# Last three macros of a graph attention layer in another order: exponentials of macro 49 ahead of the next `el`, macro 50 summed in two parts

## The chip, the cores and the metric

The kernel runs on one core of one Trainium2 chip. The metric is device time in microseconds (us) from the start of the launch to its end, as a median of several runs; lower is better. Beside it stands one profiled execution, whose trace gives every instruction's time.

## The reference

One layer of graph attention over 6250 nodes and 100000 edges (sorted by destination), 8 heads of 16, then a residual and a layer norm. Cut to what matters:

```python
hf = x @ W_fc;  h = hf.reshape(N, H, D)
el = einsum('nhd,hd->nh', h, attn_l);  er = einsum('nhd,hd->nh', h, attn_r)
e = leaky_relu(el[src] + er[dst], 0.2)
ex = exp(e - segment_max(e, dst)[dst])
a = ex / segment_sum(ex, dst)[dst]
gat = segment_sum(a[:, :, None] * h[src], dst) + bias
h_e = segment_sum(edge_attr @ W_e + b_e, dst) / max(indeg, 1)
out = layernorm(x + gat + hf / (indeg + 1) + h_e)
```

## The kernel before

**Tiles, columns and macros.** The edges lie in 782 tiles of 128. A node tile is 128 nodes, 49 in all. Every pair of an edge tile and a node tile that it touches is a *column*: 832 of them, handled 16 at a time as one *macro*, macros 0 to 51 (`MC` = 16, `NM` = 52). For each column a one-hot matrix (edges by nodes) sums rows of edges into nodes on TensorE. Such a row holds the edge's features (128) and a one, then the attention part: `h[src]` times the edge's weight (128) and the 8 weights, 265 words together. A macro's columns touch at most two node tiles as a rule, so their sums go to two PSUM banks (`ps_pair`). Which bank a column goes to stands in a table in SBUF, `btab`, 17 words a macro; TensorE's queue reads it into registers with `bank_values(m)` (the read is `TENSOR_LOAD btab`, L365). The other engines read their own tables in the same way.

**Engines.** POOL gathers `h[src]` and `el[src]` of each edge tile from a table in DRAM with an indirect DMA (L493), one after the other through the whole kernel. SyncE's queue loads the edge features of a macro two ahead, each quarter when that quarter of macro m - 2 is summed. For macro u, with v = u + 1:

- TensorE: `to_edges(u)` brings the nodes' maxima and `er` to the edges (L606, `ps_t<-nodes,ST`); `turn_S(v)` transposes the one-hots (L691, `ps_st`), `turn_el(v)` transposes the run starts and `el` (L677, L679, `ps_x`), `turn_runs(v)` the scanned maxima (L683), `maxima_to_nodes(v)` takes them to the nodes (L606, `ps_f<-V,Sb`), and `sums(u)` adds the rows of macro u into the banks (L657 clears, L662 is 265 wide, two matmuls a column in the trace). `edge_sums` and `node_sums` are the same sums in two parts, the features and the one (L623, 129 wide) and the attention part (L633, 136 wide). Before the change only macro 51 is summed so.
- VectorE: `node_maxima(u)` (L1216 to L1258; two scans, then the nodes' logits), `add_in(u - 1)` adds the banks into `acc` (L1173), `exponents` (L1264 to L1280), `rescale` with `fac` (L1287, L1289), `products(u)` (L1296, 16 of them), `run_maxima(v)` (a scan, L1190), `run_parts(v)` (L1199 to L1209), `build(u + 2)` the one-hots (L1165).
- ScalarE: `stage_er(u)` (16 copies), `take_el(v)` (16 copies out of the gathered rows, behind a wait for the gathers), `fac(u)`, `weights(u)` (the exponentials, L905 and L906), `place_starts(v)` (`startS`, L887), `place_ST(v, 0)` and `(v, 1)` (L869), masks, `starts(v + 1)`, `widen(v)`.

**Order.** Every engine runs its own list in program order, and waits on semaphores. There is no scheduler: the order is that of the code. Macros 1 to 46 are in loops, those from 47 on are written out. In the last three, VectorE also begins the final stage: `node_scales(0, 14)` and `mean_edges(0)`, `mean_edges(1)` (L1349, divide the summed features of node tiles 0 to 6 and 7 to 13), `head_scales` (L1342, L1344). Behind macro 51 comes the final stage for seven groups of seven node tiles: TensorE adds `x`, the bias and the projected features, and VectorE's `merge` (L1362) adds them to `acc`, takes the moments and hands the scales of the norm to ScalarE and POOL.

## Time and profile before

| | |
|---|---|
| median of 3 runs | 1087.49 us (1085.66 to 1087.72) |
| the profiled execution: its time, its span | 1083.86 us, 1082.0 us |
| busy: TensorE, VectorE, ScalarE, POOL | 806.3, 715.1, 517.7, 764.3 us |
| POOL's gathers | 766 |

The span is what the trace covers, and 1.9 us lie around it. Times in the rows count from the span's start. "Busy" counts instructions in an engine; register reads and branches are not in it, and show as idle time before the next instruction, put down to "issue".

### The profile page before, as it was taken

The page shows a single profiled execution, that of the slowest core. Times are in us where ns is not written, and L with a number is a line of the kernel's source. Part 1 is how long each engine was busy: PE and PEld are TensorE (multiplying, and loading weights), DVE is VectorE, ACT ScalarE, POOL GpSimd, SP SyncE. Part 2 cuts the span into 40 slices and gives each one's busy share as a digit, 9 for nine tenths or more (in the row PEclk, how much of TensorE's full clock was granted, in tenths as well). Part 3 has the DMA queues.
Part 4 walks back from the last instruction along what each step waited for, and adds up shares of the span by engine and source line. Part 5 has one row for each costly group of instructions (what it writes and reads, how often), then busy time and mean ns, then how long its engine had stood idle before and what let it go on. Part 6 is the DMA issues. An engine that isn't in the chain of part 4 may idle for free.

```text
span 1082.0 us, 32419 instructions
## 1 busy us (share of the span) xinstructions
PE 806.3 (75%) x8178; PEld 682.4 (63%) x8181; DVE 715.1 (66%) x2570; ACT 517.7 (48%) x2350; POOL 764.3 (71%) x824
## 2 busy tenths in 40 slices
PE   5757866857857866867777777877878787886894
PEld 4646655746756755756666666666767666665783
DVE  4885665756756755756756675756657566666897
ACT  3664543635444533544444444545435354544466
POOL 6777777777777777777777777777777777777002
PEclk8958796787877867776867877686777767687998
DMA  8554453443534444443534434444444435344643
GB/s 210 142 136 121 112 135 94 114 116 97 135 94 120 117 103 121 102 128 94 133 98 109 122 101 128 98 124 103 123 109 106 123 96 132 98 121 110 179 108 116
DMA packets 179794, 127.88 MB, mean 118 GB/s; under 512 B 27718, under 2 KB 167014, under 8 KB 179638
## 3 DMA queue, kind: packets, MB, share of 16 engines
q1 hardware_dynamic: 151222, 70.01, 23.2%
q0 software_dynamic: 25248, 54.90, 21.8%
q10 hardware_dynamic: 3168, 1.57, 0.6%
q14 instruction: 140, 1.15, 0.4%
q8 instruction: 16, 0.26, 0.1%
HBM read 119.77 MB, written 6.60 MB: 117 GB/s over the span
## 4 chain that ended last, share of the span: by engine, by line
POOL 34%; issue 27%; PE 19%; DVE 9%; DMA 5%; ACT 3%; POOLq 2%; DVEq 1%; ACTq 0%; SPq 0%
POOL G L493 33%; PE ps_pair L662 11%; DMA G<-node_table,srcT 4%; PE ps_t L606 3%; POOLq L516 2%; DVE rows L1296 2%; PE ps_st L691 1%; ACT ST L869 1%; DVE Sb L1165 1%; POOL rows L504 1%; DVEq L365 1%; DVE acc L1389 1%; DVE halves L1368 1%; PE ps_f L683 0%; DVE acc L1124 0%
## 5 line engine op out<-in xcount | busy, mean ns | idle before, releaser
L493 POOL DMA_INDIRECT G<-node_table,srcT x766 | 726.7, 949 | 233.5 <-issue 225.6
L662 PE MATMUL ps_pair<-rows,S 128*128 128x265 f32 x1632 | 463.1, 451 | 0.0
L662 PEld LDWEIGHTS ps_pair<-rows,S 128*128 128x128 f32 x1632 | 369.7, 230 | 80.1 <-issue 0.2
L869 ACT ACTIVATE ST<-ps_st 128x1024 bf16<-128x1024 bf16 x104 | 105.3, 1017 | 265.1 <-PE ps_st L691 239.1
L606 PE MATMUL ps_t<-nodes,ST 128*128 128x16 bf16 x2496 | 80.4, 190 | 151.6 <-issue 148.2
L1296 DVE TENSOR_TENSOR rows<-G,ps_e 128x128 f32<-128x128 f32 x832 | 171.6, 282 | 25.7 <-ACT ps_e L905 18.4
L882 ACT ACTIVATE el_now<-G 128x8 f32 x832 | 94.3, 201 | 185.1 <-POOLq L486 164.6
L606 PEld LDWEIGHTS ps_t<-nodes,ST 128*128 128x128 bf16 x2496 | 76.1, 103 | 161.4 <-issue 160.7
L1165 DVE TENSOR_TENSOR Sb<-ps_e,dlocT 128x2048 bf16<-128x2048 f32 x52 | 118.8, 2284 | 0.3 <-DVE rows L1158 0.3
L1173 DVE TENSOR_TENSOR acc<-acc,ps_pair 128x265 f32 x104 | 44.8, 431 | 83.6 <-issue 65.0
L876 ACT ACTIVATE nodes<-er_parts 128x24 f32 x832 | 99.6, 233 | 0.0
L910 ACT ACTIVATE S<-Sb 128x2048 f32<-128x2048 bf16 x52 | 98.9, 1903 | 0.0
L1264 DVE TENSOR_TENSOR zz<-el_now,ps_t 128x128 f32<-128x128 f32 x52 | 14.8, 285 | 119.5 <-PE ps_t L606 110.4
L691 PE MATMUL ps_st<-ident_b,Sb 128*128 128x128 bf16 x832 | 90.1, 294 | 0.0
L691 PEld LDWEIGHTS ps_st<-ident_b,Sb 128*128 128x128 bf16 x832 | 84.7, 140 | 2.4
L606 PEld LDWEIGHTS ps_f<-V,Sb 128*128 128x128 bf16 x2496 | 73.4, 104 | 9.0 <-DVE V L1209 6.5
L606 PE MATMUL ps_f<-V,Sb 128*128 128x9 bf16 x2496 | 75.4, 170 | 4.8 <-DVE V L1209 4.2
L526 POOL TENSOR_SCALAR acc<-acc,scales 128x128 f32<-128x128 f32 x18 | 7.8, 449 | 65.5 <-DVE scales L1382 65.5
L1252 DVE TENSOR_TENSOR fz<-m_old,er_parts 128x8 f32<-128x8 f32 x52 | 8.7, 167 | 55.7 <-issue 55.7
L679 PE MATMUL ps_x<-ident,el_now 128*128 128x128 f32 x52 | 16.4, 316 | 38.4 <-ACT el_now L882 38.3
L679 PEld LDWEIGHTS ps_x<-ident,el_now 128*128 128x128 f32 x52 | 7.6, 147 | 47.5 <-ACT el_now L882 44.9
L657 PE MATMUL ps_pair<-zeros_b 128*128 128x265 bf16 x51 | 19.8, 389 | 20.6 <-DVE rows L1296 20.3
(278 smaller groups left out, 841.3 us busy)
## 6 DMA issues: line engine op xcount, KB each, us to landing
rows<-edge_attr SPq DMA_DIRECT2D x832, 64.0 KB
G<-node_table,srcT POOLq DMA_INDIRECT x766
node_table<-acc SPq DMA_DIRECT2D x12, 272.0 KB
out<-acc SPq DMA_DIRECT2D x6, 448.0 KB
G<-x SPq DMA_DIRECT2D x4, 448.0 KB, 6.4
G<-node_table SPq DMA_DIRECT2D x4, 448.0 KB, 7.4
acc<-x ACTq DMA_DIRECT2D x6, 256.0 KB, 7.1
acc<-x SPq DMA_DIRECT2D x6, 256.0 KB, 7.8
```

The costliest lines, as they stand in the source:

```text
L493: nc.gpsimd.indirect_dma_start(out=place, out_offset=None, in_=table, in_offset=bass.IndirectOffsetOnAxis(ap=srcT[:, t:t + 1], axis=0)).th ...
L606: last = nc.tensor.matmul(o, one_hot, part, start=s == 0, stop=s == 2)
L662: nc.tensor.matmul(o, S[:, r, c, :], rows[:, r, c, 0:ROW], start=c == 0, stop=True, skip_group_check=True).then_inc(columns_summed, 1)
L679: nc.tensor.transpose(el_t, el_now[:, r, :, :].rearrange("p c h -> p (c h)"), ident[:, :]).then_inc(el_turned, 1)
L691: last = nc.tensor.transpose(ps_st[h][:, :].bitcast(BF16)[:, a * P:(a + 1) * P], Sb[:, r, h * (MC // 2) + a, :], ident_b[:, :])
L869: nc.scalar.activation(ST[:, h * (MC // 2):(h + 1) * (MC // 2), :].rearrange("p c n -> p (c n)"), ps_st[h][:, :].bitcast(BF16), ACT.Copy). ...
L876: nc.scalar.activation(nodes3[:, :, H:2 * H, c], er_parts[:, :, bass.ds(ks[c] * H, H)], ACT.Copy).then_inc(er_staged, 1)
L882: last = nc.scalar.activation(el_now[:, r, c, :], G[:, bass.ds(gs[c] + D, H)], ACT.Copy)
L910: nc.scalar.activation(S[:, r, :, :], Sb[:, r, :, :], ACT.Copy).then_inc(onehots_widened, 1)
L1165: nc.vector.tensor_tensor(Sb[:, r, :, :], iota_p.unsqueeze(1).to_broadcast([P, MC, P]), dlocT[:, bass.ds(m * MC, MC)].unsqueeze(2).to_broa ...
L1173: return nc.vector.tensor_tensor(a, a, ps_main[bank_][:, 0:ROW], ALU.add)
L1296: nc.vector.tensor_tensor(rows[:, r, c, HF:EX].rearrange("p (h d) -> p h d", d=DH), G[:, bass.ds(gs[c], D)].rearrange("p (h d) -> p h d", ...
```

## The change

The last three macros get an order of their own.

- Macro 49: ScalarE makes `fac` and the weights ahead of `take_el(50)`; half of `place_ST(50)` goes ahead of it too. TensorE turns the one-hots first, sums in four quarters and puts `turn_el(50)`, `turn_runs(50)` and `maxima_to_nodes(50)` behind the first, second and third. VectorE makes all 16 products, builds, and only then scans and splits the runs' maxima.
- Macro 50: summed as `edge_sums` and `node_sums`, of which `node_sums` now takes a part of the columns. `turn_S(51)` goes ahead of `to_edges(50)`. VectorE makes the products in two halves around the scan; `node_scales` and `mean_edges(0)` go behind `run_parts(51)`. ScalarE waits for the last gathers directly rather than through POOL's count.
- Macro 51: its banks are read with those of 49 and 50; `to_edges(51)` goes ahead of `turn_means(0)`; `mean_edges(1)` goes behind `head_scales`.

```diff
@@ TensorE: node_sums(m, r, banks, part) takes a part of the columns, as sums does @@
-            for u in range(LAST + 1, NM - 2):
+            for u in range(LAST + 1, NM - 3):
...
-                if v == NM - 2:
-                    banks_v = bank_values(v)
...
+            u, v = NM - 3, NM - 2
+            to_edges(u)
+            banks = bank_values(u)
+            banks_v = bank_values(v)
+            banks_w = bank_values(NM - 1)
+            turn_S(v, v % RING)
+            sums(u, u % RING, (u // RING + 1) * G16, banks, slice(0, QC))
+            turn_el(v, v % RING)
+            sums(u, u % RING, (u // RING + 1) * G16, banks, slice(QC, 2 * QC))
+            turn_runs(v)
+            sums(u, u % RING, (u // RING + 1) * G16, banks, slice(2 * QC, 3 * QC))
+            maxima_to_nodes(v, v % RING)
+            sums(u, u % RING, (u // RING + 1) * G16, banks, slice(3 * QC, MC))
             u, v, banks = NM - 2, NM - 1, banks_v
+            turn_S(v, v % RING)
             to_edges(u)
-            turn_S(v, v % RING)
             turn_el(v, v % RING)
-            sums(u, u % RING, (u // RING + 1) * G16, banks, slice(0, QC))
+            edge_sums(u, u % RING, (u // RING + 1) * G16, banks)
             turn_runs(v)
-            sums(u, u % RING, (u // RING + 1) * G16, banks, slice(QC, 2 * QC))
+            node_sums(u, u % RING, banks, slice(0, 2 * QC))
             maxima_to_nodes(v, v % RING)
-            sums(u, u % RING, (u // RING + 1) * G16, banks, slice(2 * QC, MC))
+            node_sums(u, u % RING, banks, slice(2 * QC, MC))
+            banks = banks_w
+            to_edges(v)
             turn_means(0)
-            banks = bank_values(v)
-            to_edges(v)
@@ ScalarE @@
-            def take_el(m, r):
+            def take_el(m, r, direct=False):
...
+                if direct:
+                    for n in range(GQ):
+                        act.wait_ge(rows_gathered[n], 16 * sum(t // GQ % GQ == n for t in range(ET)))
...
+            u, v = NM - 3, NM - 2
+            stage_er(u)
+            act.wait_ge(fac_exponent_ready, u + 1)
+            nc.scalar.activation(fac[:, :], fd[:, :], ACT.Exp).then_inc(fac_ready, 1)
+            weights(u, u % RING)
+            place_ST(v, 0)
+            take_el(v, v % RING)
+            place_starts(v)
+            place_ST(v, 1)
+            masks(v)
+            starts(v + 1)
+            widen(v, v % RING)
+            u, v = NM - 2, NM - 1
+            stage_er(u)
+            take_el(v, v % RING, direct=True)
+            act.wait_ge(fac_exponent_ready, u + 1)
+            nc.scalar.activation(fac[:, :], fd[:, :], ACT.Exp).then_inc(fac_ready, 1)
+            place_starts(v)
+            weights(u, u % RING)
@@ VectorE, at the end of each macro; mean_edges(1) goes behind head_scales in macro 51 @@
+                elif u == NM - 3:
+                    rescale(u, soft, k0, True)
+                    products(u, u % RING, gs)
+                    build(u + 2, u % RING)
+                    run_maxima(u + 1)
+                    run_parts(u + 1)
+                elif u == NM - 2:
+                    rescale(u, soft, k0, True)
+                    products(u, u % RING, gs, slice(0, MC // 2))
+                    run_maxima(u + 1)
+                    products(u, u % RING, gs, slice(MC // 2, MC))
+                    run_parts(u + 1)
+                    node_scales(0, FIRST_TILES)
+                    mean_edges(0)
```

Below, a row is an instruction of an engine's list: its line, kind and names, "x3" for three in a row. Lines of the changed kernel are 2 higher on TensorE from L651 on, and 39 higher on VectorE. TensorE behind `to_edges(49)`, before:

```order
L365 TENSOR_LOAD btab x2
L677 MATMUL ps_x<-ident,start_rep 128x128
L679 MATMUL ps_x<-ident,el_now 128x128
L691 MATMUL ps_st<-ident_b,Sb 128x128 x16
L683 MATMUL ps_f<-ident,runmax 128x128
L651 COMPARE_AND_BRANCH
L657 MATMUL ps_pair<-zeros_b 128x265
```

And of the change, at the same place:

```order
L365 TENSOR_LOAD btab x3
L693 MATMUL ps_st<-ident_b,Sb 128x128 x16
L653 COMPARE_AND_BRANCH
L659 MATMUL ps_pair<-zeros_b 128x265
L664 MATMUL ps_pair<-rows,S 128x265
```

A third read has come in, and the one-hots and the first columns are ahead of `el`. VectorE ahead of the exponents of macro 51 (L1264), before:

```order
L365 TENSOR_LOAD gtab
L1342 TENSOR_SCALAR acc<-acc 128x14x8
L1344 RECIPROCAL acc<-acc 128x14x8
L1264 TENSOR_TENSOR zz<-el_now,ps_t 128x128
L1269 SCALAR_TENSOR_TENSOR zl<-zz 128x128
```

And of the change (the 128x7x128 operation is `mean_edges(1)`):

```order
L365 TENSOR_LOAD gtab
L1381 TENSOR_SCALAR acc<-acc 128x14x8
L1383 RECIPROCAL acc<-acc 128x14x8
L1388 TENSOR_TENSOR acc<-acc,inv_deg 128x7x128
L1303 TENSOR_TENSOR zz<-el_now,ps_t 128x128
L1308 SCALAR_TENSOR_TENSOR zl<-zz 128x128
```

`mean_edges(1)` has moved from behind `run_parts(51)` to here.

## Rows read from the trace of the kernel before

**Rows 1.** The page: chain by engine, and one costly group (busy us, mean ns | idle)

```profile
POOL 34%; issue 27%; PE 19%; DVE 9%; DMA 5%; ACT 3%; POOLq 2%; DVEq 1%; ACTq 0%; SPq 0%
L869 ACT ACTIVATE ST<-ps_st 128x1024 bf16<-128x1024 bf16 x104 | 105.3, 1017 | 265.1 <-PE ps_st L691 239.1
```

**Rows 2.** Timeline of POOL and ScalarE: start, us, line, operation, idle before

```profile
1001.13 0.94 POOL L493 DMA_INDIRECT G<-node_table,srcT  x1 [0.30 <-issue]
...
993.44 0.19 ACT L981 ACTIVATE fac<-fd 128x8 f32<-128x8 f32 x1
1005.01 1.81 ACT L882 ACTIVATE el_now<-G 128x8 f32 x16 [1.59 <-POOLq L486]
```

**Rows 3.** Timeline of TensorE, 995 to 1026

```profile
995.68 0.45 PE L677 MATMUL ps_x<-ident,start_rep 128*128 128x128 f32 x1 [7.56 <-issue]
...
998.28 4.51 PE L662 MATMUL ps_pair<-rows,S 128*128 128x265 f32 x16
1002.64 1.36 PE L606 MATMUL ps_f<-V,Sb 128*128 128x9 bf16 x48
...
1012.89 0.29 PE L657 MATMUL ps_pair<-zeros_b 128*128 128x265 bf16 x1 [2.71 <-DVE rows L1296]
...
1025.29 1.55 PE L606 MATMUL ps_t<-nodes,ST 128*128 128x16 bf16 x48 [1.03 <-issue]
```

**Rows 4.** L365 on TensorE's queue: ns min/median/max, first and last start

```profile
L365 PEldq TENSOR_LOAD <-btab x5: 1369/4051/4070, 954.4 to 1021.1; - x5
...
L365 PEldq TENSOR_LOAD <-btab x1: 1369/1369/1369, 972.0 to 972.0; - x1
...
L365 PEldq TENSOR_LOAD <-btab x2: 4031/4049/4067, 987.5 to 991.6; - x2
...
L365 PEldq TENSOR_LOAD <-btab x1: 4070/4070/4070, 1021.1 to 1021.1; - x1
```

**Rows 5.** Timeline of VectorE, 1004 to 1042

```profile
1004.03 0.17 DVE L1216 TENSOR_SCALAR absent<-ps_f 128x16 f32<-128x16 f32 x1 [0.53 <-PE ps_f L606]
...
1018.18 1.09 DVE L1349 TENSOR_TENSOR acc<-acc,inv_deg 128x896 f32<-128x896 f32 x1
1019.79 0.17 DVE L1216 TENSOR_SCALAR absent<-ps_f 128x16 f32<-128x16 f32 x1 [0.52 <-PE ps_f L606]
...
1025.68 0.23 DVE L1342 TENSOR_SCALAR acc<-acc 128x112 f32<-128x112 f32 x1 [0.96 <-issue]
...
1026.88 0.29 DVE L1264 TENSOR_TENSOR zz<-el_now,ps_t 128x128 f32<-128x128 f32 x1
...
1041.17 0.69 DVE L1362 TENSOR_TENSOR acc<-acc,ps_x 128x512 f32<-128x512 f32 x1 [0.33 <-PE ps_f L752]
```

**Rows 6.** Waits of VectorE, 1004 to 1042: us in total, times, longest

```profile
DVE absent L1216 <- PE ps_f L606: 1.1, 2, 0.5
...
DVE acc L1362 <- PE ps_f L752: 0.3, 1, 0.3
```

**Rows 7.** Stretches: PE, PEld, DVE, ACT, POOL busy, clock, DMA, GB/s

```profile
1004.03:1041.17 37.14, 33.29 (x317) 28.99 (x319) 31.51 (x110) 16.20 (x64) 0.00 (x0) 0.91 0.76 198
...
1041.17:1082.00 40.83, 26.12 (x162) 19.59 (x160) 33.08 (x137) 29.09 (x88) 7.85 (x18) 0.91 0.27 79
```

**Rows 8.** Waits of ScalarE, 1041 to 1082

```profile
ACT scales L952 <- DVE moments L1371: 3.9, 3, 1.6
```

**Rows 9.** The chain that ended last: start, us, what

```profile
1004.00 3.69 PE ps_pair L662 x16
...
1013.18 3.10 PE ps_pair L662 x8
```

**Rows 10.** Stretches around TensorE's hole, columns as in rows 7

```profile
989.60:999.80 10.20, 4.12 (x24) 3.74 (x25) 3.34 (x16) 5.21 (x26) 7.54 (x8) 0.50 0.30 73
999.80:1004.00 4.20, 4.20 (x63) 3.66 (x62) 3.71 (x9) 3.62 (x18) 1.89 (x2) 1.00 0.39 91
```

**Rows 11.** Waits of all engines, 985 to 1004

```profile
DVE acc L1287 <- ACT fac L981: 4.4, 1, 4.4
```

More of the change, by code:

```diff
@@ L623, in edge_sums, with node_sums @@
                         nc.tensor.matmul(o, S[:, r, c, :], rows[:, r, c, 0:HF], start=False, stop=True, skip_group_check=True)
-            def node_sums(m, r, banks):
-                pe.wait_ge(weight_columns_ready, m + 1)
+            def node_sums(m, r, banks, part=slice(0, MC)):
+                if part.start == 0:
+                    pe.wait_ge(weight_columns_ready, m + 1)
                 with pe.If(banks[MC] < 1):
-                    for c in range(MC):
+                    for c in range(MC)[part]:
                         if c % QC == 0:
@@ L634, in node_sums @@
                                          skip_group_check=True).then_inc(columns_summed, 1)
-                with pe.Else():
-                    for c in range(MC):
-                        if c % QC == 0:
-                            pe.wait_ge(products_ready, m * MC + (c + QC))
-                        if c > 0:
-                            pe.wait_ge(sums_added, m * MC + (c + 1))
-                        nc.tensor.matmul(ps_main[0][:, 0:ROW], S[:, r, c, :], rows[:, r, c, 0:ROW],
-                                         start=True, stop=True, skip_group_check=True).then_inc(columns_summed, 1)
+                if part.stop == MC:
+                    with pe.Else():
+                        for c in range(MC):
+                            if c % QC == 0:
+                                pe.wait_ge(products_ready, m * MC + (c + QC))
+                            if c > 0:
+                                pe.wait_ge(sums_added, m * MC + (c + 1))
+                            nc.tensor.matmul(ps_main[0][:, 0:ROW], S[:, r, c, :], rows[:, r, c, 0:ROW],
+                                             start=True, stop=True, skip_group_check=True).then_inc(columns_summed, 1)
             def sums(m, r, round_m, banks, part=slice(0, MC)):
@@ L876, in stage_er @@
                     nc.scalar.activation(nodes3[:, :, H:2 * H, c], er_parts[:, :, bass.ds(ks[c] * H, H)], ACT.Copy).then_inc(er_staged, 1)
-            def take_el(m, r):
+            def take_el(m, r, direct=False):
                 gs = columns(ENG.Activation, gtab, m, MC, GMAX)
-                act.wait_ge(quarters_landed, act.value_load(dtab[0:1, bass.ds(m, 1)], min_val=1, max_val=NQ))
+                if direct:
+                    for n in range(GQ):
+                        act.wait_ge(rows_gathered[n], 16 * sum(t // GQ % GQ == n for t in range(ET)))
+                else:
+                    act.wait_ge(quarters_landed, act.value_load(dtab[0:1, bass.ds(m, 1)], min_val=1, max_val=NQ))
                 for c in range(MC):
@@ L975, in _ @@
             slot(LAST, LAST % RING, (LAST + 1) % RING, True, True)
-            for u in range(LAST + 1, NM - 1):
+            for u in range(LAST + 1, NM - 3):
                 v = u + 1
@@ L986, in _ @@
                 masks(v)
-                if v < NM - 1:
-                    starts(v + 1)
+                starts(v + 1)
                 widen(v, v % RING)
+            u, v = NM - 3, NM - 2
[8 more added lines that the diff above has]
+            masks(v)
+            starts(v + 1)
+            widen(v, v % RING)
[6 more added lines that the diff above has]
+            weights(u, u % RING)
+            place_ST(v, 0)
+            place_ST(v, 1)
+            masks(v)
+            widen(v, v % RING)
             stage_er(NM - 1)
@@ L1408, in _ @@
                     head_scales(0, FIRST_TILES)
+                    mean_edges(1)
                 exponents_at(u, u % RING, soft)
@@ L1414, in _ @@
                     gs = columns(ENG.DVE, gtab, u, MC, GMAX)
-                if u < NM - 2:
+                if u < NM - 3:
                     rescale(u, soft, k0, True)
@@ L1420, in _ @@
                     products(u, u % RING, gs, slice(MC // 2, MC))
+                    build(u + 2, u % RING)
+                elif u == NM - 3:
+                    rescale(u, soft, k0, True)
+                    products(u, u % RING, gs)
+                    build(u + 2, u % RING)
+                    run_maxima(u + 1)
[8 more added lines that the diff above has]
+                    mean_edges(0)
                 else:
@@ L1423, in _ @@
                     products(u, u % RING, gs)
-                    if u < NM - 1:
-                        run_maxima(u + 1)
-                        node_scales(0, FIRST_TILES)
-                        mean_edges(0)
-                        run_parts(u + 1)
-                        mean_edges(1)
                 assert soft.n == SOFT, soft.n
-                if u + 2 < NM:
-                    build(u + 2, u % RING)
             node_scales(FIRST_TILES, EARLY)
```

## Prediction

> **What bounds the kernel now.** Read the page first: one engine's indirect gathers lead the chain that ended last for most of the span (POOL 34%) [rows 1]. The last of them runs at 1001.13 to 1002.07, and ScalarE takes the last `el` (macro 51) from 1005.01 on [rows 2]. All before that is paced by POOL's gathers, which the change leaves alone, so only the order of work in the last 80 us can matter. Then the timelines of TensorE and VectorE from 984 on, beside the chain. TensorE ends the products of macro 49's node values (`to_edges(49)`) at 988.12 and does nothing until 995.68 [rows 3]. It is not waiting for `el`: that was in place at 993.4 (ScalarE goes on to `fac` at 993.44) [rows 2]. What fills the hole is its own queue, which reads the table of banks into registers: two reads, from 987.5 to 991.6 and on for 4.03 us, so to 995.65 [rows 4]. From 995.68 TensorE works without a hole to 1004.00, where `maxima_to_nodes(50)` ends, and VectorE's `node_maxima(50)` starts at 1004.03 [rows 3, 5]. From there VectorE is the bound: in the 37.14 us to 1041.17 it waited for TensorE 0.5 and 0.3 us only (L1216 of macro 51 and the first merge, L1362; the first 0.5 us of the row are the wait that ends at 1004.03); what else it lost are its own register reads and the gaps between dependent operations [rows 5, 6]. After 1041.17 it keeps the lead, 33.1 us busy of 40.8, and ScalarE there waits for VectorE's moments (3.9 us) [rows 7, 8]. So the question is: when does `maxima_to_nodes(50)` end, and what does VectorE do between it and the first merge?
>
> **The change part by part.**
>
> *The bank reads.* Before, macro 49's turn in TensorE's queue has two reads and macro 50's one. Now three stand in a row behind `to_edges(49)`. In the trace a read of this table took 1.37 us once (at 972.0, macro 48) and 4.03 to 4.07 us in the four other cases, those of macros 49, 50 and 51 among them, and the two that stand in a row did not overlap [rows 4]. The third, macro 51's, took 4.07 us where it stood, so three end at about 995.65 + 4.07 = 999.7. TensorE resumes 4.0 us later. The read taken away further on gives 1.03 us of TensorE time ahead of 1025.29, but there TensorE is not what VectorE waits for: it starts L1264 at 1026.88, right behind its own `head_scales` from 1025.68 on [rows 3, 5]. That gain is worth nothing. The Trainium skill (Runtime: NRT & Kernel Launch, Instruction fetch mechanics) puts such a load at some 200 ns a register; 17 registers would be an estimated 3.4 us, and my sum 0.65 us less. The 1.37 us of macro 48's read does not agree with one price a register.
>
> *TensorE's order for macro 49.* Now: `turn_S(50)`, a quarter of the sums, `turn_el(50)`, a quarter, `turn_runs(50)`, a quarter, `maxima_to_nodes(50)`, the last quarter. Before, two quarters stood ahead of the maxima, now three. From 995.68 to 1004.00 is 8.3 us, one quarter (four columns, eight matmuls) costs 3.69 / 2 = 1.85 us at full clock [rows 3, 9], so `maxima_to_nodes(50)` ends 10.2 us after the resume: at 999.7 + 10.2 = 1009.9, 5.9 us later than before. The clock was granted at 0.50 until 999.8 and at 1.00 after it, that is until 4.1 us past the resume [rows 10]; I take the same ramp behind the longer hole. Were a quarter to run on a lower clock it costs up to 3.10 us, as the first of macro 50 did [rows 9]: 1.25 us more each.
>
> *Exponentials of macro 49 ahead of the next `el`.* ScalarE no longer makes `fac` and the weights wait for the gather of macro 50; VectorE's wait of 4.4 us before L1287 goes [rows 11]. The products of macro 49 and `build(51)` can then follow at once on the exponents. But TensorE did not wait for them: its sums begin at 998.28 behind its own work, with no wait in the row, and now begin at about 1002 [rows 3]. This gain is cover and nothing more. ScalarE's `place_ST(50, 0)` now stands ahead of `take_el(50)` and waits for `turn_S(50)`, until about 1000.7; then 1.0 us of copy and 1.8 us of `el` reach 1004 [rows 1, 2], and `turn_el(50)` comes up behind the first quarter at about 1004.7. Level, no loss. `take_el(51)` follows near 1010, the gathers have landed by 1005 [rows 2]: waiting for the gathers directly gives nothing.
>
> *VectorE from `node_maxima(50)` on.* All that it did between 1004.03 and 1026.88 it still does, `mean_edges(1)` too: that only moves from 1018.18, ahead of macro 51's maxima, to behind the two `head_scales` operations and ahead of L1264 [rows 5]. It is 1.09 us either way. The order does fill the 0.52 us in which L1216 waited for TensorE, and the 0.33 us ahead of the first merge go since TensorE's chain of macro 51 is then ahead: its sums end near 1038.7 and its first edge part near 1043.3, VectorE arrives near 1046 [rows 5, 6]. Check of `maxima_to_nodes(51)`: products(50) now start near 1017.8 and are cut in two by the scan, the run's parts end near 1022.4, the maxima near 1023.8; `node_scales` and `mean_edges(0)`, now behind the parts, keep VectorE until 1024.1. No hole but perhaps 0.3 us of its register read.
>
> *The edge part of macro 50.* `edge_sums(50)` can start before the products exist, while TensorE used to wait 2.71 us there [rows 3]. It costs one more clearing and 16 columns twice instead of once, but both lie in front of VectorE's work until 1021; TensorE gains slack that no one asks for.
>
> **Sum.** + 4.0 (third read) + 1.9 (one more quarter ahead of the maxima) - 0.5 - 0.3 (VectorE's waits that go) = + 5.1 us against this execution's 1083.86: 1088.9. The median of the runs before is 1087.49, 3.6 us above this execution; the same 5.1 on it gives **1092.6 us**, 0.47% slower. What a measurement of this kernel can tell from no change is about 0.2%, 2.2 us.
>
> **Rivals.**
> - *The third read is short.* At 1.37 us, the least in the rows: 1.4 + 1.9 - 0.8 = + 2.5, 1090.0. For it: one in five was [rows 4]. Against: it is macro 51's read, which took 4.07 us itself. 0.07.
> - *All three are short, faster.* The place is the hole after `to_edges(49)`, the price 4.0 us for every read or two of them. If the reads in a row took 1.37 us each, TensorE would resume at 987.5 + 4.1 = 991.6, where before it came at 995.68, and the new order would let it work on the sums of macro 49 without `el(50)`: - 4.1 + 1.9 - 0.8 = - 3.0, 1084.5. It decides if the hole is shorter than 5.6 us (7.56 now). Against: both reads there are long already. 0.05. The Trainium skill (DMA: Bandwidth & Descriptors, Latency and other measured facts) gives about 600 ns as the floor of such a load; by that figure the change would be on this side, and no read of the trace is as short.
> - *VectorE isn't the bound.* If the end hung on something that does not shift, the late transfers of `x` and the table say, the delay of `maxima_to_nodes(50)` is absorbed: within 0.2%, 1087.5. Against: 0.8 us of waits for another engine in 37 us [rows 6], and ScalarE waiting for VectorE behind it [rows 8]. 0.08.
> - *The clock or a second wait adds.* The hole is now 11.5 us, and the edge and attention parts leave new short holes (near 1019 and 1026). If three quarters run at the price of 3.10 us, + 3.7 more, 1096. More likely a part of it, + 1 to + 2.5. 0.12.
> - *The forecast*, 1091.5 to 1094: 0.68.
>
> **How the numbers follow.** Slower by over 0.2%: the forecast, the clock case and most of the short-read case, 0.68 + 0.12 + 0.05 = 0.85. Within 0.2%: 0.08 and the rest of the short read, 0.09. Faster: 0.06. The range leaves out the faster and the hidden case, and reaches from the short third read, 1090.0, to half of the clock case, 1095.0.
>
> **What the new profile would show.** Three reads of the bank table in a row on TensorE's queue, 12.1 us together, and a hole of about 11.5 us ahead of `turn_S(50)`, which starts near 999.7; `node_maxima(50)` near 1009.9; VectorE's wait for `fac` gone; its first operation on macro 51's exponents near 1032 and the first merge near 1046; VectorE waiting for TensorE under 0.5 us between. I am wrong if TensorE resumes before 996, or if the first merge comes later than 1048 or earlier than 1043.

## The result and the profile after

| | before | changed |
|---|---|---|
| median of the runs, us | 1086.87 (4 runs, 1085.66 to 1087.72) | 1092.93 (4 runs, 1091.79 to 1093.72) |
| profiled execution, us | 1083.86 | 1092.71 |
| its span, us | 1082.0 | 1090.9 |
| ratio of the runs | | 1.0056, 95% interval 1.0038 to 1.0073 |

The change makes the kernel slower by 6.1 us (1092.93 - 1086.87); the interval makes that 4.1 to 7.9 us. The forecast was 1092.6.

Read the page first, as before [rows 1]. The gathers' line leads again, and "issue" has grown:

```profile
POOL 40%; issue 30%; PE 12%; DVE 9%; ACT 3%; POOLq 2%; DVEq 2%; DMA 2%; ACTq 0%; SPq 0%
```

Where the tail differs is seen on TensorE's timeline (start, us, line, operation, idle before), which answers to [rows 3]:

```profile
989.98 1.55 PE L606 MATMUL ps_t<-nodes,ST 128*128 128x16 bf16 x48
1003.27 1.86 PE L693 MATMUL ps_st<-ident_b,Sb 128*128 128x128 bf16 x16 [11.75 <-issue]
...
1005.15 3.45 PE L664 MATMUL ps_pair<-rows,S 128*128 128x265 f32 x8
...
1008.66 1.96 PE L664 MATMUL ps_pair<-rows,S 128*128 128x265 f32 x8
...
1010.56 1.96 PE L664 MATMUL ps_pair<-rows,S 128*128 128x265 f32 x8
1012.36 1.36 PE L606 MATMUL ps_f<-V,Sb 128*128 128x9 bf16 x48
...
1031.42 1.53 PE L606 MATMUL ps_t<-nodes,ST 128*128 128x16 bf16 x48 [1.98 <-DVE nodes L1283]
```

`to_edges(49)` ends at 991.53 (989.98 + 1.55). Then 11.75 us pass, where before 7.56 us passed. "issue" says that TensorE waited for no other engine. Its queue tells what it did, by the row that answers to [rows 4]: line, ns min/median/max, first and last start.

```profile
L365 PEldq TENSOR_LOAD <-btab x3: 4037/4037/4048, 990.9 to 999.1; - x3
```

Three reads in a row, 12.1 us together, from 990.9 to 999.1 + 4.0 = 1003.1; the first matmul starts at 1003.27. Behind it come three quarters of the sums of macro 49 (the L664 rows above, eight matmuls each) and only then `maxima_to_nodes(50)`, at 1012.36. The gathers and `el` were not late: POOL's last gather and ScalarE's rows, which answer to [rows 2], lie around the end of the hole, and ScalarE itself waits 11.07 us for TensorE's transposed one-hots.

```profile
1004.38 1.02 ACT L882 ACTIVATE ST<-ps_st 128x1024 bf16<-128x1024 bf16 x1 [11.07 <-PE ps_st L693]
1006.37 1.81 ACT L899 ACTIVATE el_now<-G 128x8 f32 x16 [0.96 <-issue]
...
1003.27 0.94 POOL L493 DMA_INDIRECT G<-node_table,srcT  x1 [0.30 <-issue]
```

VectorE's timeline, which answers to [rows 5], gives the marks that the prediction named: `node_maxima(50)`, `node_maxima(51)`, `mean_edges(1)` at its new place, macro 51's exponents, and the first merge (L1401).

```profile
1013.75 0.17 DVE L1255 TENSOR_SCALAR absent<-ps_f 128x16 f32<-128x16 f32 x1 [1.92 <-PE ps_f L606]
...
1028.12 0.17 DVE L1255 TENSOR_SCALAR absent<-ps_f 128x16 f32<-128x16 f32 x1 [0.31 <-issue]
...
1035.03 1.03 DVE L1388 TENSOR_TENSOR acc<-acc,inv_deg 128x896 f32<-128x896 f32 x1
1035.97 0.28 DVE L1303 TENSOR_TENSOR zz<-el_now,ps_t 128x128 f32<-128x128 f32 x1
...
1050.02 0.69 DVE L1401 TENSOR_TENSOR acc<-acc,ps_x 128x512 f32<-128x512 f32 x1
```

The stretches (columns as in [rows 7]) complete it: from `node_maxima(50)` to the first merge, from there to the end, and the clock behind the hole, which answers to [rows 10].

```profile
1013.75:1050.02 36.27, 32.41 (x354) 28.91 (x356) 31.30 (x109) 19.13 (x77) 0.00 (x0) 0.95 0.73 195
1050.02:1090.90 40.88, 24.11 (x150) 18.03 (x148) 33.09 (x137) 26.98 (x81) 7.85 (x18) 0.91 0.27 79
...
1003.30:1007.40 4.10, 4.10 (x23) 3.57 (x24) 0.00 (x0) 2.06 (x11) 0.92 (x1) 0.50 0.18 40
1007.40:1009.40 2.00, 2.00 (x10) 1.64 (x9) 0.23 (x1) 1.32 (x10) 0.00 (x0) 0.81 0.00 0
```

With these marks the tail can be compared piece by piece, each piece measured from its own start, so that it doesn't matter when the tail begins:

| piece of the tail | before | changed | difference | forecast |
|---|---|---|---|---|
| hole behind `to_edges(49)` | 7.56 | 11.75 | +4.2 | +4.0 |
| TensorE resumes to `node_maxima(50)` | 8.35 | 10.48 | +2.1 | +1.9 |
| `node_maxima(50)` to first merge | 37.14 | 36.27 | -0.9 | -0.8 |
| first merge to the end | 40.83 | 40.88 | +0.1 | 0 |
| sum | | | +5.5 | +5.1 |

The two profiled spans differ by 8.9 us. The other 3.4 us lie ahead of the hole: `to_edges(49)` ended at 988.12 before and at 991.53 here. They don't come from the change, which touches nothing there: the profiled execution of before was 3.0 us under its median, the changed one on its median. In e1 below, whose code up to that point is that of before, `to_edges(49)` starts at 989.15 and so ends at 990.70, between the two.

### The profile page after: what moved, and what is told of

It is laid out like the page before. It is cut to its first block, busy times and chain, and to the rows that moved or that the text cites. A ratio compares the mean times of both kernels' runs of the same rounds, so it can differ in the third digit from the quotient of the medians.

```text
span 1090.9 us, 32500 instructions
## 1 busy us (share of the span) xinstructions
PE 804.3 (74%) x8211; PEld 680.4 (62%) x8214; DVE 714.7 (66%) x2570; ACT 518.1 (47%) x2350; POOL 765.9 (70%) x824
## 4 chain that ended last, share of the span: by engine, by line
POOL 40%; issue 30%; PE 12%; DVE 9%; ACT 3%; POOLq 2%; DVEq 2%; DMA 2%; ACTq 0%; SPq 0%
POOL G L493 39%; PE ps_pair L664 6%; PE ps_t L606 2%; DVE rows L1335 2%; POOLq L516 2%; PE ps_st L693 1%; ACT ST L882 1%; DVE Sb L1204 1%; ACT el_now L899 1%; DVEq L365 1%; POOL rows L504 1%; DMA G<-x,srcT 1%; DVE acc L1394 1%; DMA G<-node_table,srcT 1%; DVE halves L1407 1%
## 5 line engine op out<-in xcount | busy, mean ns | idle before, releaser
L664 PE MATMUL ps_pair<-rows,S 128*128 128x265 f32 x1600 | 453.5, 451 | 0.0
L664 PEld LDWEIGHTS ps_pair<-rows,S 128*128 128x128 f32 x1600 | 362.2, 230 | 78.4
L693 PE MATMUL ps_st<-ident_b,Sb 128*128 128x128 bf16 x832 | 89.9, 293 | 11.8 <-issue 11.8
L693 PEld LDWEIGHTS ps_st<-ident_b,Sb 128*128 128x128 bf16 x832 | 84.7, 140 | 14.5 <-issue 11.8
L685 PE MATMUL ps_f<-ident,runmax 128*128 128x128 f32 x52 | 22.1, 424 | 18.0 <-DVE runmax L1229 14.4
```

What stands on the lines that cost most here:

```text
L664: nc.tensor.matmul(o, S[:, r, c, :], rows[:, r, c, 0:ROW], start=c == 0, stop=True, skip_group_check=True).then_inc(columns_summed, 1)
L693: last = nc.tensor.transpose(ps_st[h][:, :].bitcast(BF16)[:, a * P:(a + 1) * P], Sb[:, r, h * (MC // 2) + a, :], ident_b[:, :])
```

## The experiments

Two theories stood against each other. *The reads:* TensorE's queue reads 17 words of the bank table before it can go on, three such reads now stand where two stood, and VectorE, the bound behind them, has all its work later by that; the new order adds some 1 to 2 us. *The order:* the loss is that of the rearranged sums, and the read is hidden. Later runs ask why the reads are long, and whether VectorE is really the bound. Each ratio is against the kernel before, measured on the same chip beside it; +3.4 us, say, is the ratio's excess over 1 times that chip's time.

**e1. Only the third read, on the kernel before.**

```diff
                     banks_v = bank_values(v)
+                    banks_w = bank_values(NM - 1)
...
-            banks = bank_values(v)
+            banks = banks_w
             to_edges(v)
```

> The kernel before with one edit: macro 51's bank read stands behind those of 49 and 50, nothing else moves. Theory (TensorE's queue reads one after another and VectorE's last work hangs on it): three reads of 4.05 us in a row, TensorE's hole behind to_edges(49) 7.6 -> 11.6 us, node_maxima(50) about 12.4 us behind the resume's old mark, i.e. 4.0 us later against to_edges(49); time +3.2 to +4.0 us (VectorE's 0.5 and 0.3 us waits further on absorb some). Rival (reads hidden, VectorE not the bound): hole longer but time within 1 us of the kernel before.

Measured: 1090.85 against 1087.78, ratio 1.0031 (1.0020 to 1.0042), +3.4 us. Nothing but one read has moved, and more than half of the loss is there. TensorE's and VectorE's timeline of e1:

```profile
1002.34 0.45 PE L677 MATMUL ps_x<-ident,start_rep 128*128 128x128 f32 x1 [11.64 <-issue]
...
1011.47 0.17 DVE L1217 TENSOR_SCALAR absent<-ps_f 128x16 f32<-128x16 f32 x1 [1.32 <-PE ps_f L606]
...
1048.05 0.69 DVE L1363 TENSOR_TENSOR acc<-acc,ps_x 128x512 f32<-128x512 f32 x1
```

The hole is 4.1 us longer than before. From the resume to the first merge it takes 45.7 us (1048.05 - 1002.34), before 45.5 (1041.17 - 995.68). Within this, `node_maxima(50)` comes 9.13 us behind the resume, 0.8 later than before's 8.35, in the same order of work. The stretches of e1 show why: its clock stayed low for longer. Whether the longer hole is the reason is asked in e4.

```profile
1002.30:1006.40 4.10, 4.06 (x24) 3.68 (x25) 2.92 (x14) 2.73 (x7) 1.88 (x2) 0.50 0.25 53
1006.40:1008.40 2.00, 2.00 (x7) 1.54 (x6) 2.00 (x9) 2.00 (x5) 0.00 (x0) 0.58 0.03 8
```

Before, it was back at 1.00 4.1 us after the resume [rows 10]. VectorE makes up for most of the 0.8: from `node_maxima(50)` to the first merge e1 takes 36.6 us, before 37.1.

**e2. The change, with the third read back at its old place.**

```diff
             banks_v = bank_values(v)
-            banks_w = bank_values(NM - 1)
...
-            banks = banks_w
+            banks = bank_values(v)
             to_edges(v)
```

> The change with one edit: macro 51's bank read goes back, now directly ahead of to_edges(51), where TensorE waits for VectorE anyway (1.98 us). Theory: two reads in a row, hole 11.75 -> 7.7 us; the end comes 3.5 to 4 us earlier than the change, so +1.5 to +2.5 us against the kernel before, the rest being the third quarter ahead of maxima_to_nodes(50). Rival (the cost lies in the order of macro 50 and 51, edge and attention parts): under 1 us less than the change.

Measured: 1088.40 against 1087.78, ratio 1.0012 (1.0003 to 1.0021), +1.3 us. Of the change's 1.0056 most is gone. The timeline of e2: TensorE at the hole and ahead of `to_edges(51)`, where the read now stands, then VectorE's `node_maxima(50)` and its first merge:

```profile
998.03 1.87 PE L693 MATMUL ps_st<-ident_b,Sb 128*128 128x128 bf16 x16 [7.65 <-issue]
...
1027.22 1.52 PE L606 MATMUL ps_t<-nodes,ST 128*128 128x16 bf16 x48 [3.16 <-issue]
...
1008.40 0.17 DVE L1254 TENSOR_SCALAR absent<-ps_f 128x16 f32<-128x16 f32 x1 [1.92 <-PE ps_f L606]
...
1044.63 0.69 DVE L1400 TENSOR_TENSOR acc<-acc,ps_x 128x512 f32<-128x512 f32 x1
```

The hole is 7.65 us. Ahead of 1027.22, where the read now stands, TensorE is idle for 3.16 us, 1.2 more than the 1.98 it waits there in the change, and VectorE never waits for that. From the resume to the first merge (1044.63) e2 takes 46.6 us, the change 46.75 (1050.02 - 1003.27), e1 45.7. So the order alone costs about 1 us, by the marks and by the ratio alike. With a hole as long as before's, `node_maxima(50)` comes 10.37 us behind the resume, 2.0 later than before's 8.35, and from there to the first merge it is 36.23 us, 0.9 less than before's 37.14. The theory of the order alone has fallen: it is right for a fifth of the loss.

**e3. The change, with 20 words a macro in the table in place of 17.** The rows of [rows 4] had one read of 1.37 us, macro 48's, and four of 4.0. With 17 words of 4 bytes a macro, macro 48's row starts 48 x 68 = 3264 bytes into the table, a multiple of 16; those of 49, 50 and 51 start 4, 8 and 12 bytes past one. Each macro's 17 values are the same in e3; only three unused words are put behind them.

```diff
+    BP_ = MC + 4
...
-        btab = sb("btab", [1, CP // MC * (MC + 1)], I32)
+        btab = sb("btab", [1, CP // MC * BP_], I32)
...
-                return columns(ENG.PE, btab, m, MC + 1, 1, MC + 1)
+                return columns(ENG.PE, btab, m, MC + 1, 1, BP_)
...
-            by_macro = btab[:, :].rearrange("p (m c) -> p m c", c=MC + 1)
+            by_macro = btab[:, :].rearrange("p (m c) -> p m c", c=BP_)
```

> The change with the bank table laid out 20 words a macro instead of 17, so that each macro's 17 words start at a multiple of 16 bytes. Theory: the length of a read hangs on where it starts (macros 48, 44, 40 ... took 1.37 us, all others 4.05), so all reads take 1.37 us; the hole behind to_edges(49) falls from 11.75 to about 3.5 us, after which el(50) and the gathers set the pace; end 5 to 8 us earlier than the change, 0 to 3 us faster than the kernel before. Rival (the short read is a matter of when, not where: what else the port or the queue does): reads still 4.05 us, time as the change.

Measured: 1083.13 against 1087.78, ratio 0.9956 (0.9943 to 0.9969): 4.8 us faster than before, and, ratio against ratio, 1.0% below the change. All 52 reads of the kernel before, over the whole span:

```profile
L365 PEldq TENSOR_LOAD <-btab x52: 1360/4041/4070, 66.5 to 1021.1; - x52
```

Taken one by one, 13 of these 52 are short, 1.36 to 1.56 us, and they are those of macros 0, 4, 8 and so on to 48, whose rows start at a multiple of 16 bytes. The other 39 took 4.03 to 4.07 us. Those of e3:

```profile
L366 PEldq TENSOR_LOAD <-btab x52: 1355/1365/1552, 66.1 to 990.4; - x52
```

e3's timeline at the hole and at the first merge:

```profile
991.90 1.77 PE L694 MATMUL ps_st<-ident_b,Sb 128*128 128x128 bf16 x16 [3.70 <-issue]
...
1002.17 0.17 DVE L1256 TENSOR_SCALAR absent<-ps_f 128x16 f32<-128x16 f32 x1 [1.81 <-PE ps_f L607]
...
1039.08 0.69 DVE L1402 TENSOR_TENSOR acc<-acc,ps_x 128x512 f32<-128x512 f32 x1
```

The hole has shrunk by 8.05 us (11.75 to 3.70), three times 2.7. The page's group of `to_edges` matmuls puts that beside the rest of the kernel. Before:

```profile
L606 PE MATMUL ps_t<-nodes,ST 128*128 128x16 bf16 x2496 | 80.4, 190 | 151.6 <-issue 148.2
```

and in e3:

```profile
L607 PE MATMUL ps_t<-nodes,ST 128*128 128x16 bf16 x2496 | 81.2, 191 | 68.5 <-issue 63.9
```

TensorE is rid of 83 us of idle time ahead of these matmuls, over all macros. The change with short reads is 10.9 us faster than with long ones (1.0056 - 0.9956 = 0.0100), give or take 2.4, and 8.05 us of that is the one hole behind the last gathers. That the other macros gave so little for their idle time fits the gathers, which lead the chain there; no run tests that by itself.

**e4. The change, with two quarters of sums ahead of the maxima of macro 50, as before, in place of three.** It asks after the prediction's second term.

```diff
             turn_runs(v)
-            sums(u, u % RING, (u // RING + 1) * G16, banks, slice(2 * QC, 3 * QC))
             maxima_to_nodes(v, v % RING)
-            sums(u, u % RING, (u // RING + 1) * G16, banks, slice(3 * QC, MC))
+            sums(u, u % RING, (u // RING + 1) * G16, banks, slice(2 * QC, MC))
```

> The change with one edit: maxima_to_nodes(50) stands behind two quarters of the sums of macro 49, as before the change, instead of three. Theory: node_maxima(50) starts 1.8 us earlier behind TensorE's resume (10.5 -> 8.7 us), and the end 1.3 to 1.8 us earlier than the change. Rival (VectorE is not the bound from there on): end as the change.

Measured: 1094.41 against 1087.78, ratio 1.0062 (1.0049 to 1.0075). Nothing came back. The timeline of e4 shows where the quarter reappears, on TensorE (the first quarter of the sums, then `maxima_to_nodes(50)`) and on VectorE:

```profile
1004.88 2.73 PE L664 MATMUL ps_pair<-rows,S 128*128 128x265 f32 x8
...
1011.50 1.37 PE L606 MATMUL ps_f<-V,Sb 128*128 128x9 bf16 x48 [1.16 <-DVE V L1247]
...
1012.91 0.17 DVE L1254 TENSOR_SCALAR absent<-ps_f 128x16 f32<-128x16 f32 x1 [1.47 <-PE ps_f L606]
...
1018.39 1.01 DVE L1211 TENSOR_TENSOR acc<-acc,ps_pair 128x265 f32 x2 [1.70 <-PE ps_pair L664]
...
1020.56 0.29 DVE L1302 TENSOR_TENSOR zz<-el_now,ps_t 128x128 f32<-128x128 f32 x1 [1.17 <-PE ps_t L606]
...
1051.93 0.69 DVE L1400 TENSOR_TENSOR acc<-acc,ps_x 128x512 f32<-128x512 f32 x1
```

`node_maxima(50)` came 9.9 us behind the resume at 1003.00, 0.6 us sooner than in the change, since TensorE now waited 1.16 us for VectorE's `V` where the third quarter had stood. Then `add_in(49)` waited 1.70 us for the end of the sums and the exponents of macro 50 1.17 us for `to_edges(50)`. VectorE needs all four quarters before it needs `to_edges(50)`; a quarter moved back behind the maxima is late there. The two quarters also took 5.51 us (3.83 before), as the clock was granted at 0.67 in that stretch (1012.9 to 1018.1). From the resume to the first merge e4 takes 48.9 us, 2.2 more than the change; the slow quarters account for 1.7 of that, so at full clock e4 would by this estimate still be no faster than the change.

Two more things are read here. Even without the third quarter `node_maxima(50)` comes 1.56 us later behind the resume than before's 8.35, since `V` itself is late: it is made from what `turn_runs(50)` hands over, and in the new order `turn_runs(50)` stands behind two quarters of sums, in the old one ahead of them all. And the first quarter took 2.73 us here and 3.45 in the change, at the same place behind holes of 11.76 and 11.75 us. From 4.1 to 6.1 us after the resume the clock was granted at 1.00 in e4 and e7 and at 0.81 in the change and e8, all with holes of 11.7 to 11.8 us. So e1's low clock (0.58 there) is not settled by the length of the hole; it differs from run to run.

**e5. The kernel before, with 20 words a macro.** The same edit of the table as in e3.

> The kernel before with the bank table at 20 words a macro, its order untouched. The two reads behind to_edges(49) fall from 8.1 to 2.7 us, so TensorE would be ready some 3 us after to_edges(49), but in the old order it then stands before turn_el(50) and waits for the gather of macro 50 (el(50) was in place 5.3 us after to_edges(49) in the trace of before). Theory: hole 7.6 -> about 5.4 us, end 2 to 3 us before the kernel before, and 1.5 to 3 us behind the change with the same table: that is what the new order of macro 49 is worth once the reads are short. Rival (the change's order is worth nothing or less even so): as fast as the change with the padded table or faster, 4 to 5 us under before.

Measured: 1084.09 against 1087.26, ratio 0.9966 (0.9954 to 0.9978), -3.7 us. Its timeline behind `to_edges(49)`:

```profile
992.03 0.45 PE L678 MATMUL ps_x<-ident,start_rep 128*128 128x128 f32 x1 [2.17 <-issue]
995.63 0.47 PE L680 MATMUL ps_x<-ident,el_now 128*128 128x128 f32 x1 [3.15 <-ACT el_now L883]
...
995.84 0.29 DVE L1288 TENSOR_TENSOR acc<-acc,fac 128x128 f32 x1 [4.73 <-ACT fac L982]
...
1039.84 0.69 DVE L1363 TENSOR_TENSOR acc<-acc,ps_x 128x512 f32<-128x512 f32 x1
```

Two reads of 1.37 us leave a hole of 2.17 us, 5.4 less than 7.56, but TensorE then waits 3.15 us for `el(50)`, which was hidden behind the long reads, and VectorE 4.73 us for `fac`, which ScalarE makes only behind `el(50)`. These are the waits that the new order of macro 49 was to take away.

**e6. e5, with the order of macro 49 alone taken from the change.** TensorE, ScalarE and VectorE work through macro 49 as in the change, with macro 51's read back at its place, and macros 50 and 51 stay as before.

```diff
-            for u in range(LAST + 1, NM - 2):
+            for u in range(LAST + 1, NM - 3):
...
+            u, v = NM - 3, NM - 2
+            to_edges(u)
+            banks = bank_values(u)
+            banks_v = bank_values(v)
+            turn_S(v, v % RING)
+            sums(u, u % RING, (u // RING + 1) * G16, banks, slice(0, QC))
+            turn_el(v, v % RING)
...
+            act.wait_ge(fac_exponent_ready, u + 1)
+            nc.scalar.activation(fac[:, :], fd[:, :], ACT.Exp).then_inc(fac_ready, 1)
+            weights(u, u % RING)
+            place_ST(v, 0)
+            take_el(v, v % RING)
```

> Only the macro 49 part of the change, with the bank table at 20 words; macros 50 and 51 in the order of before (one read of their own, macro 50 summed whole). Theory: the edge and attention parts of macro 50 buy nothing, since VectorE is the bound there, so time as the change with the padded table, within 1 us either way. Rival (the two parts are where its 4.8 us come from): 2 us or more slower than it.

Measured: 1081.75 against 1087.26, ratio 0.9948 (0.9934 to 0.9961), the fastest of all kernels here: 5.7 us under the kernel before and 1.0056 - 0.9948 = 1.08% under the change. e6's timeline:

```profile
989.35 1.05 PE L694 MATMUL ps_st<-ident_b,Sb 128*128 128x128 bf16 x16 [2.28 <-issue]
...
1000.02 0.17 DVE L1255 TENSOR_SCALAR absent<-ps_f 128x16 f32<-128x16 f32 x1 [1.82 <-PE ps_f L607]
...
1036.61 0.69 DVE L1401 TENSOR_TENSOR acc<-acc,ps_x 128x512 f32<-128x512 f32 x1
```

The wait for `el(50)` is gone. By the ratios this part of the change gains 2.0 us once the reads are short (0.9966 to 0.9948), but the two intervals overlap. The marks show less: from the end of `to_edges(49)` (989.86 in e5, 987.08 in e6) to the first merge it is 50.0 us in e5 and 49.5 in e6. Part of what was won comes back as a wait of VectorE of 1.30 us for macro 50's `fac` (at 1007.41). So a small gain is likely, and its size is not shown. The rest of the change, the edge and attention parts, the third read and the order of macros 50 and 51, is in e3 and not in e6, and e3 is no faster (0.9956, intervals overlapping).

**e7. The change, with four operations of 128x384 more on VectorE, each waiting for the last.**

```diff
                     mean_edges(1)
+                    for _ in range(4):
+                        ep.after()
+                        ep.done(nc.vector.tensor_tensor(spare[:, :, :], node_rows(2)[:, 0:3, 0:D],
+                                                        node_rows(2)[:, 0:3, 0:D], ALU.mult))
```

> The change plus four dependent VectorE operations of 384 elements into a spare buffer (about 0.5 us each, 2.1 us together) ahead of the exponents of macro 51; they add nothing to the output. Theory (VectorE is the bound from node_maxima(50) to the merges): +2.1 us on the change. Rival (it has slack): under +0.7 us.

Measured: ratio 1.0074 (1.0060 to 1.0088), 2.0 us more than the change's 1.0056, though the two intervals overlap, so the marks have to decide. The four operations took 2.32 us, the row of e7:

```profile
1034.73 2.32 DVE L1453 TENSOR_TENSOR spare<-acc 128x384 f32<-128x384 f32 x4
```

and the resume to first merge took 48.9 us (1002.13 to 1051.02) against 46.75, 2.1 more.

**e8. The change, with eight clearing matmuls more on TensorE ahead of the last edge sums.**

```diff
             turn_means(0)
+            for _ in range(4):
+                for bank_ in fin_banks[0]:
+                    nc.tensor.matmul(bank_[:, 0:BANK], zeros_b[:, 0:P], zeros_b[:, :], start=True, stop=True)
             clear(fin_banks[0])
```

> The change plus eight more clearing matmuls of 512 columns (about 0.22 us each, 1.8 us together) ahead of edge_sums(51); the bank they clear is cleared anyway. Theory: TensorE has some 2.4 us of slack against the first merge there, so +0 to +0.5 us on the change. Rival (TensorE is the bound): +1.8 us.

Measured: ratio 1.0049 (1.0035 to 1.0063), no more than the change. The eight matmuls took 1.8 us (from 1036.58 to 1038.39), and the edge sums of macro 51 start 34.0 us behind the resume, in the change 32.3. Yet resume to first merge is 46.7 us (1005.04 to 1051.75), as in the change. TensorE has room there, VectorE has none.

**e9. e6, with `mean_edges(0)` and `mean_edges(1)` on POOL, idle by then.**

```diff
+            for b in range(2):
+                pool.wait_ge(node_scales_ready, 1)
+                e = node_rows(b)[:, :, 0:D]
+                nc.gpsimd.tensor_tensor(e, e, inv_deg[:, b * EB:(b + 1) * EB, 0:1].to_broadcast([P, EB, D]),
+                                        ALU.mult).then_inc(pool_means, 1)
...
-                    mean_edges(0)
                     run_parts(u + 1)
-                    mean_edges(1)
```

> The macro 49 part with the 20-word table (as the run before it), and mean_edges(0) and mean_edges(1) moved from VectorE to POOL, which is idle from 1003 to 1052. Theory (VectorE is the bound from node_maxima(50) on): VectorE loses 2.1 us of work there, of which its wait for maxima_to_nodes(51) gives back up to 1 us; end 1 to 2 us before that kernel, 6.5 to 7.5 us before the kernel before. Rival (POOL and VectorE get in each other's way): POOL's two operations stretch VectorE's, no gain or a loss.

Measured: 1081.99 against 1086.75, ratio 0.9961 (0.9948 to 0.9974). VectorE was relieved of two operations of 1.09 us, yet nothing was gained over e6's 0.9948. The timeline of POOL and VectorE:

```profile
1015.34 3.34 POOL L526 TENSOR_TENSOR acc<-acc,inv_deg 128x896 f32<-128x896 f32 x2 [10.45 <-DVE inv_deg L1387]
...
1015.75 0.29 DVE L1247 TENSOR_TENSOR V<-ps_f,lastT 128x128 f32<-128x128 f32 x1 [0.50 <-PE ps_f L692]
1015.96 1.10 DVE L1249 TENSOR_SCALAR V<-lastT 128x16 f32<-128x16 bf16 x1
1017.10 1.74 DVE L1253 TENSOR_TENSOR V<-V 128x144 f32<-128x144 f32 x1
1018.87 0.31 DVE L1257 TENSOR_TENSOR V<-V 128x144 f32<-128x144 f32 x1
1020.65 0.17 DVE L1264 TENSOR_SCALAR absent<-ps_f 128x16 f32<-128x16 f32 x1 [1.47 <-PE ps_f L613]
```

POOL's two operations take 1.67 us each. L1249, 0.17 us elsewhere, ends at 1017.06, where the first of them has just ended (1017.01); L1253, 0.31 us elsewhere, lasts until 1018.84, the end of the second being 1018.68. L1247, with one of its inputs in PSUM, runs at its usual 0.29. So VectorE was relieved of 2.2 us and loses 0.93 + 1.43 = 2.4 us by being held up. It also waits 1.47 us for TensorE's maxima (L1264), where e6, with `mean_edges(1)` in that place, waits 0.5: about 1 us of the relief could not have been won in any case. The Trainium skill (SBUF — State Buffer, Who interferes with whom) has these two engines share one pair of ports under a lock that is held for a full instruction, and a VectorE operation with two SBUF inputs contend with one of GpSimd's that reads SBUF; by that rule L1253 would have to last as long as POOL's operation, and the trace agrees, 1.74 beside 1.67 us. L1249 has a single SBUF input and was held up too, here and in e10 (0.94 us); that rule on two inputs does not explain it, and what holds it is not shown beyond its end, which is that of POOL's first operation.

**e10. e9, with VectorE's reads of its own table moved ahead of `node_maxima` in macros 50 and 51.**

```diff
-                ks, k0 = node_maxima(u, soft, True, columns(ENG.DVE, ktab, u - 1, MC + 1, KD))
+                ks_now = columns(ENG.DVE, ktab, u - 1, MC + 1, KD)
+                if u >= NM - 2:
+                    gs = columns(ENG.DVE, gtab, u, MC, GMAX)
+                ks, k0 = node_maxima(u, soft, True, ks_now)
```

> The same, and VectorE's reads of the row table for macros 50 and 51 stand ahead of node_maxima, where it waits for TensorE, instead of behind the exponents and behind add_in, where they held it for 1.15 and 0.96 us. Theory: another 1 to 2 us earlier, 8 to 9 us before the kernel before. Rival (the reads do not fit into the waits): no gain.

Measured: 1082.01 against 1086.75, ratio 0.9957 (0.9944 to 0.9969), no more than e9. In the profiles `node_maxima(50)` to first merge fell from 38.4 us (1003.21 to 1041.57) to 37.2 (1002.33 to 1039.56), while two waits of VectorE for TensorE grew to 2.25 and 2.26 us. If there is a gain it is under what these runs can tell.

**e11. The change, with 18 words a macro, one run.** The edit of e3 with `BP_ = MC + 2`: every second macro starts at a multiple of 16 bytes, the others 8 bytes past one.

> The change with the bank table at 18 words a macro, so even macros start at a multiple of 16 bytes or 8 bytes past one. One look, at the reads: if only a start at 16 bytes is fast, macros 0, 2, 4 (multiples of 144 bytes, 16-byte aligned for every even macro) read in 1.37 us and odd ones, 8 bytes past, in 4.05; if 8 bytes do, all read in 1.37 us.

Measured: 1089.57, one run. Its reads, of the whole span and of the tail:

```profile
L366 PEldq TENSOR_LOAD <-btab x52: 1356/2801/4077, 67.2 to 996.0; - x52
...
L366 PEldq TENSOR_LOAD <-btab x3: 1356/4047/4048, 990.5 to 996.0; - x3
```

Of the three in the tail, macro 50's (900 words in, a multiple of four) took 1.36 us, those of 49 and 51 4.05. A start 8 bytes past a multiple of 16 is as dear as one 4 or 12 past it. Over the whole span every second read is short, 1.36 to 1.56 us, and every other one takes 4.05 to 4.08. What counts is the start at a multiple of 16 bytes, and not the place in the program.

## Why the prediction came true, and where it did not

**The total.** 1092.6 was forecast and 1092.93 measured, which is nearer than the argument deserves. The forecast difference was +5.1 us and the measured one +6.1 (4.1 to 7.9); 0.6 of that 1.0 was made up because the forecast stood on a base of 1087.49, where the four runs of before have a median of 1086.87. That part is luck.

**The hole.** Forecast +4.0 us, measured +4.2 in the profile; e1 gives +3.4 (2.2 to 4.6) for the read alone, and e2 takes it back. The argument held for a reason that it did not have. It priced macro 51's read at 4.07 us because that read had taken 4.07 where it stood. e3 and e11 show why a read keeps its price when it moves: the price goes by where the macro's row starts in the table, so macro 51's is dear everywhere and macro 48's cheap. That one read in five was short was no chance of one in five for this read, and the rival of a short third read deserved no chance at all in this kernel. The trace of before had the answer: over its whole span the short reads are every fourth one. Of the Trainium skill's figure (Runtime: NRT & Kernel Launch, Instruction fetch mechanics), an estimated 3.4 us for 17 registers, the runs now show both sides: 1.37 us when aligned, 4.05 otherwise, and neither is 3.4. The figure is for registers loaded from HBM, and this table lies in SBUF, so it was no price for this read. The prediction also said that no read of the trace is as short as 600 ns. That holds for the bank table, not for the trace: ScalarE's 52 reads of one word each (L880) took 0.28 us.

**The order.** Forecast +1.9, measured +2.1, and +2.0 in e2, whose hole is as long as before's: the size was right. The step as written failed. The prediction said that one more quarter of sums ahead of the maxima costs the 1.85 us of that quarter. e4 took the quarter out, and `node_maxima(50)` came only 0.6 us sooner (9.91 against 10.48 us behind the resume), 1.56 us later than before, and the time stayed (1.0062). What the prediction left out is that `turn_runs(50)`, which stood ahead of all the sums, now stands behind two quarters of them, so that `V` is ready only 8.4 us behind the resume in e4 and 8.6 in the change. The third quarter mostly fills the time until then. That the forecast and the measured size agree is luck. No run put `turn_runs(50)` back at its old place, so its share of the 2.0 us is read from the timelines and not tested.

**The clock.** The prediction took the ramp of before behind the longer hole, and priced quarters on a low clock as a rival. In the change the first three quarters took 3.45, 1.96 and 1.96 us, so hardly any of that rival came. In e1 the slower return of the clock cost 0.8 us at `node_maxima(50)`; e4 and e7 show it back in time behind holes as long.

**VectorE's waits.** Forecast -0.8, measured -0.9. The wait of L1216 for TensorE is gone, at L1255 of macro 51 a wait of 0.31 us for VectorE's own read stands as foreseen, and the first merge waits for nothing. The sum counted the 0.8 us of waits and not the new 0.31; what evens it out is that VectorE is also busy for 0.2 us less in this piece (31.30 against 31.51) and loses a little less in gaps. The term's size is partly luck.

**VectorE as the bound.** Shown by the pair e7 and e8 for the piece from macro 51's exponents to the first merge: 2.3 us more on VectorE cost 2.1 by the marks, eight clearing matmuls more on TensorE (1.8 us there) cost nothing. The rival that VectorE isn't the bound falls there. Ahead of it, and behind the first merge, that VectorE is the bound rests on the waits alone.

**The edge and attention parts buy nothing.** e6 lacks them, e3 has them, and e3 is not faster. That agrees with the forecast.

**The absolute marks missed.** The prediction gave 999.7 for the resume, 1009.9 for `node_maxima(50)`, 1032 for the exponents and 1046 for the first merge, and called itself wrong if the merge came after 1048. They came at 1003.27, 1013.75, 1035.97 and 1050.02. All four are 3.6 to 4.0 us late, 3.4 of which they share: `to_edges(49)` ended that much later. The test was badly set. It tied the marks to one execution's start of the tail, though the text knew that this execution was 3.6 us under the median. Measured from the end of `to_edges(49)`, the merge was forecast 57.9 us on (1046 - 988.12) and came 58.5 us on.

**The rival on the other side.** It said: faster, if the hole is shorter than 5.6 us. On the chip the reads were not short, so it didn't come; e3 makes them short, the hole is 3.70 us and the kernel is faster than before by 0.44% (0.31 to 0.57). The forecast of that rival, -3.0 us, would be 1084.5, and e3 measured 1083.13. But e5 is nearly as fast without any of the change.

What stays open: how the new order's 2.0 us ahead of `node_maxima(50)` divide between the later `turn_runs(50)` and the rest, how much the order of macro 49 gains once the reads are short, and why the clock returns at different times behind holes of one length.

## What to carry to other kernels

When an engine's idle time ends with "issue", look at its queue: a read of a table into registers can cost as much as two quarters of real work, and it is best made short (start each row at a multiple of 16 bytes) or put where the engine has slack. Before work is reordered around such a hole, shorten the hole: the wait that this order removes was hidden behind the long reads (e5 shows it, 3.15 us), so here the order brought only its cost. When a price in a trace has two values, look at all its cases before calling one of them chance: five reads showed one short, all 52 showed every fourth. Set the marks of a forecast from the last event that the change does not touch, and not from the start of the span.

## What the runs showed of the hardware

- A read of 17 words into TensorE's registers takes 1.36 us when it starts at a multiple of 16 bytes, and 4.05 us at 4, 8 or 12 bytes past one (52 reads each in e3, e11 and before; the first one of a run took up to 1.56). That is a factor of three for the same words.
- TensorE's clock came back at different times behind holes of like length: from 4.1 to 6.1 us after the resume it was granted at 0.58 in e1 (hole 11.64 us), 0.81 in the change and e8 (11.75 and 11.74), and 1.00 in e4 and e7 (11.76 and 11.73). Before, behind a hole of 7.56 us, it was at 1.00 from 4.1 us on. These are shares of the full 2.4 GHz, and 0.50 is the lower level, 1.2 GHz.
- POOL's `tensor_tensor` of 128x896 held up two VectorE operations with inputs in SBUF until it ended: 0.17 us became 1.10 and 0.31 became 1.74 in e9. One with an input in PSUM beside it kept its 0.29 us. Work moved to an idle POOL was not free for VectorE.
